# Loading x in eight pieces and normalising in eight groups of four tiles

### What does this kernel compute?

```python
def _layernorm(x, axis=-1, eps=1e-05):
    m = jnp.mean(x, axis=axis, keepdims=True)
    v = jnp.var(x, axis=axis, keepdims=True)
    return (x - m) / jnp.sqrt(v + eps)
...
xn = _layernorm(x, axis=-1)
x = x + _L0_attn_ref(xn, ...) + _L0_ffn_ref(xn, ...)
# attention: Q, K, V = xn W + b; softmax(Q K^T / 8) V; W_O
# ffn: scores = sigmoid(xn @ router_weight.T), top 8 of 32, experts, shared expert
```

### What does the change do?

SyncE loads x as eight pieces of four tiles (512 KB) instead of four of eight tiles. GpSimd works on eight groups of four tiles. VectorE measures group c (statistics and aggregation) and only then normalises group c - 1. The number of tiles, the operations on each and all that follows are the same.

```diff
-        x_loaded = m.sems("x_loaded", 4)
+        x_loaded = m.sems("x_loaded", NC)
...
-            for g in range(4):
-                sp.dma_start(x_sb[:, g * XG:(g + 1) * XG, :],
-                             io["x"][g * XG * P:(g + 1) * XG * P, :].rearrange("(t p) d -> p t d", p=P)
-                             ).then_inc(x_loaded[g], 16)
+            for c in range(NC):
+                sp.dma_start(x_sb[:, c * TPC:(c + 1) * TPC, :],
+                             io["x"][c * CH:(c + 1) * CH, :].rearrange("(t p) d -> p t d", p=P)
+                             ).then_inc(x_loaded[c], 16)
...
-            for g in range(4):
-                tiles = slice(g * XG, (g + 1) * XG)
-                wait_apart(pool, moments_done, g + 1, pool_waits)
+            for c in range(NC):
+                tiles = slice(c * TPC, (c + 1) * TPC)
+                wait_apart(pool, moments_done, c + 1, pool_waits)
                 nc.gpsimd.tensor_scalar(veps[:, tiles], moments[:, tiles, 1], EPS, None, ALU.add
                                         ).then_inc(pool_step, 1)
-                wait_apart(pool, pool_step, g + 2, pool_waits)
+                wait_apart(pool, pool_step, c + 2, pool_waits)
                 nc.gpsimd.tensor_tensor(rstd[:, tiles], veps[:, tiles], minus_half[:, tiles], ALU.pow
                                         ).then_inc(rstd_done, 1)
...
-            for g in range(4):
-                tiles = range(g * XG, (g + 1) * XG)
-                dve.wait_ge(x_loaded[g], 16)
+            def measure(c):
+                tiles = range(c * TPC, (c + 1) * TPC)
+                dve.wait_ge(x_loaded[c], 16)
                 for t in tiles:
                     last = nc.vector.bn_stats(stats[:, t, :], x_sb[:, t, :])
                 last.then_inc(stats_done, 1)
-                dve.wait_ge(stats_done, g + 1)
+                dve.wait_ge(stats_done, c + 1)
                 for t in tiles:
                     last = nc.vector.bn_aggr(moments[:, t, :], stats[:, t, :])
                 last.then_inc(moments_done, 1)
-                dve.wait_ge(moments_done, g + 1)
-                dve.wait_ge(rstd_done, g + 1)
-                for t in tiles:
+
+            def normalise(c):
+                dve.wait_ge(moments_done, c + 1)
+                dve.wait_ge(rstd_done, c + 1)
+                for t in range(c * TPC, (c + 1) * TPC):
                     last = nc.vector.tensor_scalar(xn[:, t, :], x_sb[:, t, :], moments[:, t, 0:1],
                                                    rstd[:, t:t + 1], ALU.subtract, ALU.mult)
-                    if t % TPC == TPC - 1:
-                        last.then_inc(xn_done, 1)
+                last.then_inc(xn_done, 1)
+
+            measure(0)
+            for c in range(1, NC):
+                measure(c)
+                normalise(c - 1)
+            normalise(NC - 1)
```

More of the change, by code:

```diff
@@ L167, in project_and_route @@
         block = stack.enter_context(nc.Block())
-        XG = NT // 4
         ZR = SLOTS // P // 4
```

### Where does the old version spend its time?

One profiled execution on the slowest core, in us unless ns is written; L12 is line 12 of the kernel. 1 busy time (PEld: TensorE's weight loads), 2 busy tenths in 40 slices (PEclk: granted clock), 3 DMA queues, 4 the chain that ended last, 5 costly groups with the idle time before them and its releaser, 6 DMA issues.

```text
span 3147.0 us, 53899 instructions
## 1 busy us (share of the span) xinstructions
PE 3072.5 (98%) x13443; PEld 1593.1 (51%) x13444; DVE 2625.1 (83%) x2773; ACT 1965.5 (62%) x3797; POOL 2099.5 (67%) x2148
## 2 busy tenths in 40 slices
PE   7999999999899999999999999999999999999998
PEld 3355444565455555555555554455555555555553
DVE  7711444334999999999999998999999999999995
ACT  4511420244677777777777776777777777777775
POOL 4877773011577777777777776677777777777776
PEclk9999999999899999999999999999999999999999
DMA  8921887665888898899888888988888888888887
GB/s 310 359 93 38 305 276 178 200 226 198 218 214 208 220 220 222 221 219 228 218 215 219 220 212 209 248 217 220 223 221 219 229 216 221 212 221 218 208 214 181
DMA packets 318996, 685.52 MB, mean 218 GB/s; under 512 B 120749, under 2 KB 170680, under 8 KB 318544
## 3 DMA queue, kind: packets, MB, share of 16 engines
q1 hardware_dynamic: 289744, 626.48, 75.7%
q0 software_dynamic: 29184, 58.22, 5.8%
HBM read 198.37 MB, written 159.51 MB: 114 GB/s over the span
## 4 chain that ended last, share of the span: by engine, by line
PE 69%; DMA 2%; DVE 1%; SPq 1%; issue 1%; ACT 0%; POOL 0%; ACTq 0%; POOLq 0%
PE ea_ps L1136 28%; PE ea_ps L1168 26%; PE ea_ps L1183 9%; PE ea_ps L1149 6%; SPq L960 1%; DMA ea_moved<-ea_blocks 1%; DVE ea_half_max L1263 1%; DVE ea_blocks L1280 1%; DMA out<-ahead_acc 0%; SPq L813 0%; ACT ea_prob L1218 0%; ACT ea_scaled L1230 0%; DVE ea_neg_max L1268 0%; SPq L820 0%; SPq L943 0%
## 5 line engine op out<-in xcount | busy, mean ns | idle before, releaser
L1218 ACT ACTIVATE ea_prob<-ea_ps,ea_neg_max 128x1024 f32<-128x1024 f32 x1024 | 1150.4, 1123 | 319.4 <-DVE ea_neg_max L1268 290.8
L1263 DVE TENSOR_REDUCE ea_half_max<-ea_ps 128x1 f32<-128x1024 f32 x1024 | 1202.0, 1215 | 20.4 <-PE ea_ps L1136 18.9
L1280 DVE STREAM_TRANSPOSE ea_blocks<-ea_prob 128x1792 f32<-128x1792 f32 x512 | 1042.8, 2037 | 3.5 <-DMA ea_moved<-ea_blocks 1.8
L1077 POOL COPY ea_moved<-ea_blocks 32x1792 f32<-32x1792 f32 x512 | 857.4, 1675 | 147.1 <-DVE ea_blocks L1280 51.2
L1136 PE MATMUL ea_ps<-ahead_k_hl,ahead_q_hh 128*128 128x512 f32 x2048 | 853.6, 417 | 20.1 <-ACT ea_prob L1218 19.8
L1168 PE MATMUL ea_ps<-ea_moved,ea_v 128*64 128x512 f32 x3584 | 859.9, 593 | 5.5 <-DMA ea_moved<-ea_blocks 5.5
L1136 PE MATMUL ea_ps<-ahead_k_hl,ahead_q_ll 128*128 128x512 f32 x2048 | 808.3, 395 | 0.0
L1092 POOL TENSOR_TENSOR ahead_acc<-ahead_acc,ea_scaled 128x256 f32<-128x256 f32 x512 | 376.2, 735 | 227.7 <-ACT ea_scaled L1230 103.2
L1168 PEld LDWEIGHTS ea_ps<-ea_moved,ea_v 128*64 128x64 f32 x3584 | 261.6, 137 | 352.6 <-issue 297.1
L1230 ACT ACTIVATE ea_scaled<-ea_ps,ea_inv 128x256 f32<-128x256 f32 x512 | 242.9, 474 | 312.0 <-PE ea_ps L1183 309.2
L1136 PEld LDWEIGHTS ea_ps<-ahead_k_hl,ahead_q_hh 128*128 128x128 f32 x2048 | 387.8, 189 | 94.2 <-ACT ea_prob L1218 28.3
(11 more groups left out here) (112 smaller groups left out, 2561.4 us busy)
## 6 DMA issues: line engine op xcount, KB each, us to landing
ea_moved<-ea_blocks SPq DMA_DIRECT2D x1536, 224.0 KB, 6.1
ahead_k_hl<-k_parts SPq DMA_DIRECT2D x64, 512.0 KB, 8.0
ahead_q_hh<-q_parts SPq DMA_DIRECT2D x128, 256.0 KB, 4.7
ahead_q_ll<-q_parts SPq DMA_DIRECT2D x128, 256.0 KB, 6.2
xbuf<-pr_zeros SPq DMA_DIRECT2D x32, 512.0 KB, 3.9
q_parts<-pr_part_hi SPq DMA_DIRECT2D x64, 256.0 KB, 2.4
q_parts<-pr_part_lo SPq DMA_DIRECT2D x64, 256.0 KB, 2.6
k_parts<-pr_part_hi SPq DMA_DIRECT2D x64, 256.0 KB
```

The costliest lines, as they stand in the source:

```text
L1077: nc.gpsimd.tensor_copy(moved[r * 32:(r + 1) * 32, parity, r, :, :, :], blocks[r * 32:(r + 1) * 32, parity, r, :, :, :]).then_inc(diag_don ...
L1218: nc.scalar.activation(prob[:, i % 2, half * 1024:(half + 1) * 1024], ps[:, banks[0]:banks[1], :].rearrange("p b c -> p (b c)"), ACT.Exp, ...
L1263: nc.vector.tensor_reduce(half_max[:, i % 2, half:half + 1], ps[:, banks[0]:banks[1], :], AX.XY, ALU.max).then_inc(max_step, 1)
L1280: nc.vector.transpose(blocks[:, parity, :, j, :, :].rearrange("p c t k -> p t c k"), prob[:, (s["s"] - 1) % 2, 0:MOVED * P].rearrange("p ( ...
```

### How fast was the old version?

| | |
|---|---|
| median of three runs | 3151.83 us (3149.22 to 3153.5) |
| the profiled execution's own time | 3148.62 us |
| its span | 3147.0 us |
| TensorE busy in the span | 98% |
| VectorE, ScalarE, GpSimd busy | 83%, 62%, 67% |
| mean granted TensorE clock | 0.994 |
| bytes moved per second, 0 to 7 us | 200 GB/s |
| the same, 7 to 14 us | 352 GB/s |
| VectorE starts on x | 7.14 us |
| first projection on TensorE | 48.87 us |

### Did it help?

Run time stayed within half a per cent, down by 0.25%.

| | before | after |
|---|---|---|
| median of ten runs | 3151.97 us (3149.22 to 3158.02) | 3145.07 us (3141.28 to 3149.63) |
| ratio, with 95% interval | | 0.9975 (0.9967 to 0.9984) |
| profiled execution's own time | 3148.62 us | 3145.00 us |
| its span | 3147.0 us | 3143.4 us |

The kernel is faster by 0.25%, about 7.9 us by the ratio, between 5.0 and 10.4 by its interval; the two medians differ by 6.9 us. One later execution of the kernel before took 4985.81 us at a mean granted clock of 0.575; it is counted in no median or ratio here. The two spans differ by only 3.6 us.

What follows compares the result with a forecast made beforehand. One chain (load, VectorE norm, TensorE logits, first projection) bounds the first 49 us; TensorE's 3.22 us per chunk becomes the pace, projections start at about 40.2 instead of 48.87, 8.7 us off: 3143.3 us, between 3138.5 and 3148.5.

Steps and rivals of the forecast that it cites:

- the start of routing: After the norm: bias addition of 8.69 us moves from 39.92 to about 31.5, so routing starts at about 40.2 us.
- The main cause of the gain: Norm on VectorE: without four waits for GpSimd's root, 8.8 us, a group of four tiles takes 3.0 us.
- VectorE's side: Norm: VectorE starts at about 5.6 us, waits about 0.5 first and 0.9 last, is done at about 31 to 32.
- The shift of the pace to TensorE: Turning and logits: TensorE's 3.22 us per chunk exceeds VectorE's 3.0, so TensorE becomes the pace.
- The mis-sized term: TensorE's chunks: last starts at 13.9 + 6 x 3.22 = 33.2 us instead of 41.87, projections 7.0 us later.
- The gain kept afterwards: After first projection: 8.7 us stays off, DMA engines nearly idle from 40 to 49 us; some tenths may go.
- The way to a slower kernel: Load of x: eight pieces land nearly together at about 16 us, stage ends 2 us later, 3154 us; slower 0.03.

### Why was the prediction right, and which term of it was off?

**What was expected and what came.** The forecast was 3143.3 us, between 3138.5 and 3148.5, with the first projection and the start of routing 8.7 us sooner. Measured were 3145.07 us and a first projection at 41.18 instead of 48.87 us, 7.69 sooner. The kernel took 0.9975 (0.9967 to 0.9984) of the time before, a gain of 5.0 to 10.4 us, so the whole time does not tell a gain of 7.7 us from one of 8.7, and the steps are judged by the events in the traces.

**The main cause of the gain.** Before the change VectorE stood idle four times, 8.8 us in all, for GpSimd to turn the variances into roots, and TensorE stood idle behind it. Taking the statistics of the next group in that time removes the waits: 0.3 us of them is left. That this is what pays was shown by parts. With the eight loads and eight groups kept but each group normalised straight after its own statistics, eight waits of together 12.3 us came back, the first projection fell back to 49.25 us, and the kernel took 0.9995 (0.9984 to 1.0005) of the time before. With the look-ahead alone, on four loads and four groups, the first projection came at 44.27 us and the kernel took 0.9980 (0.9971 to 0.9990). So the look-ahead gives 4.6 us of the 7.7, and the finer groups and loads give the other 3.1 only on top of it. Of those 3.1, the load in eight pieces is 1.0 us: with four loads back in the full change the first projection came at 42.21 instead of 41.18. These shares come from one profile of each kernel, and a second profile of the kernel before had its first projection 1.7 us later.

**VectorE's side: right in direction, too cautious.** The forecast had VectorE start at 5.6 us, with a first wait of 0.5 and a last one of 0.9, and finish at 31 to 32. It started at 5.28, had no first wait and a last one of 0.35, and finished at 29.8. GpSimd's power of four tiles took 1.05 us where that of eight had taken 1.68, and the forecast had kept the full 2.2 us of wait for the smaller group; with each group of four normalised straight after its own statistics the wait was 1.5 to 1.6. The earlier start brought the second chunk to TensorE at 13.21 us, where the forecast had it at 13.9. The earlier end moved nothing, since VectorE no longer set the pace.

**The shift of the pace to TensorE: right.** The forecast held that TensorE, with 3.22 us per chunk, would take over from VectorE's 3.0, so that VectorE's greater gain (10.1 us) would not come through. From the third chunk on the chunks followed at 3.22 us, and the last started at 34.19. Routing, which the forecast tied to the end of the bias addition as well, waited for the scores alone: the addition ran from 29.81 to 38.50 us, and routing started at 41.14, 7.69 us sooner than before (48.83).

**The mis-sized term.** The forecast counted 3.22 us for each of six steps from the second chunk to the last, 13.9 + 6 x 3.22 = 33.2. The first of these steps took 4.87 us, which is 1.65 more; the rest of the sum was 0.7 early (the second chunk came at 13.21, not 13.9), and together that is the 1.0 us by which 41.18 lies behind the forecast of 40.2. In that step a row of eight transposes took 1.94 us and the first four logit matmuls 3.07, which is 242 and 768 ns for each on the mean, against 136 and 475 once TensorE had been at work for a while, and the 3.22 us had been read from a stretch at the higher rate. In a second profile of the same kernel the step took 5.42 us. The rows to see it stood in the trace before (timeline rows, then a stretch whose third number from the right is the granted clock):

```profile
14.29 3.41 PE L498 MATMUL pr_ps<-keep_ident,pr_xn 128*128 128x128 f32 x16 [14.29 <-DVE pr_xn L358]
...
32.00 3.07 PE L478 MATMUL pr_ps<-pr_xnT,pr_wr 128*32 128x512 f32 x4
```

```profile
32.00:34.00 2.00, 2.00 (x4) 0.54 (x4) 2.00 (x8) 0.59 (x1) 0.00 (x0) 0.50 1.02 418
```

The first sixteen transposes took 213 ns each there, and in the stretch with the granted clock at 0.50 the logit matmuls took the same 768 ns on the mean. With 34 extra transposes run by TensorE while it had nothing to do, the step fell to 2.90 us and the first projection came at 39.18 instead of 41.18. So TensorE was at its lower level, 1.2 GHz, when the first rows came, having done nothing before them, and that cost 2.0 us at the first projection. At the higher level this step is shorter than 3.22 us, since no scores are turned back in it yet (0.36 us in each later step). The 2.0 us did not reach the end of the kernel: at the last scatter the kernel with the extra transposes had no lead left over the kernel after (504.82 against 504.77 us).

The Trainium skill, in "TensorE: Matmul & The Clock Gate", section "What's actually happening", says that the throttled state is the default and that activity releases it. The runs agree: the first logit matmuls behind an idle start were the slow ones, 768 ns, and those behind 34 transposes were not, 475 ns.

**The gain kept afterwards: right, with one thing unseen.** The forecast expected the lead to be kept because the DMA engines were idle just ahead of the first stores. They still were (4 GB/s from 42 to 44 us and 0 from 44 to 46, the first store issued at 45.82), and the lead was kept: 7.69 us at the first projection, 7.70 at the first scatter, 7.60 at the last, 7.56 at the start of the attention. In the profiled pair it then fell to 4.77 us at the attention's last maximum. A second profile of the kernel before had an attention of 2340.53 us, where the first had 2337.07 and the two of the kernel after 2339.86 and 2340.00; over eight profiles of six kernels it lay between 2336.91 and 2342.92 us, and two kernels with the look-ahead were among the shortest (2337.15 and 2336.91). So a short attention in the profiled execution of before accounts for the shrinking lead; a cost of the change is not needed for it, though two profiles of each kernel do not exclude one of about a microsecond. In the second profile of the kernel after 2.0 us of the lead went earlier, between the last scatter and the first expert's load, a time that lay between 20.3 and 23.0 us over the same eight profiles. The timed runs, 0.9975 and in a repeat 0.9978, are 7.9 and 6.9 us, in line with 7.7.

**A thing the forecast did not have: the clock falls in the kernel before.** In one profile of the kernel before the granted clock fell to 0.50 once, around 32 to 34 us; in a second one twice, around 24 to 26 and 40 to 42. The falls around 32 and 24 us cost the first projection about a tenth of a microsecond at most: VectorE had the rows of the seventh chunk ready only at about 38.6 us (half of a pass of 2.68 us that began at 37.21), and TensorE took them up at 38.65 and 38.73 us. The one around 40 us met the last two chunks, where TensorE sets the pace: the last step took 4.88 us instead of 3.22, and the first projection came at 50.61 us instead of 48.87. In both profiles of the kernel after the record shows no fall before the first projection, and that came at 41.18 and 41.94. Against the second profile of before the lead is 9.4 us, against the first 7.7. Whether such falls come often enough to add to the gain of the median is not shown.

**The way to a slower kernel.** The forecast named pieces that share the DMA engines and land together at about 16 us. They landed in turn: VectorE waited for x once, until 5.28 us, and never after that. The Trainium skill, in "DMA: Bandwidth & Descriptors", section "Bandwidth", advises transfers of 1 MiB or more for three quarters of the peak rate, on measurements of transfers issued from GpSimd. With eight behind one another on SyncE's queue the traces show no clear loss from halving them: over four profiles each, the rate from 7 to 14 us was 352 to 359 GB/s with pieces of 512 KB and 350 to 354 with those of 1 MB, and from 5 to 10 us 340 to 361 and 347 to 361.

### What carries over to other kernels?

When an engine waits on a short detour through another one, count how many of its own instructions could run in that time, and put the next group's first half there; only then do finer groups and finer loads pay, since they add waits as well. After each wait that is removed ask which engine sets the pace next, and take its step from a stretch in the same state of the clock as the one it will run in: a first step behind an idle TensorE took 4.87 us here where 2.90 would have done. For a gain of a quarter of a per cent compare the same events in both traces and the medians of many runs, not two spans.

### What did the runs show of the hardware?

- The granted clock of the profile reads 1.00 from 10 to 18 us in the kernel after, while a transpose takes 242 ns and a logit matmul 768 on the mean, the durations of the stretch recorded at 0.50 in the kernel before. There the durations showed the lower level and the printed clock did not. Four logit matmuls took 3.07 us in that profile and 3.62 in a second one of the same kernel, against 1.90 later.
- In the two profiles of the kernel before the granted clock fell to 0.50 three times, soon after TensorE had waited for rows for 1.66, 1.95 and 1.63 us, at other places in the two. A wait of 2.81 us in the first of them was followed by no fall, nor was one of 1.99 us in the kernel with the extra transposes.
- GpSimd's power on 128x4 values took 1.05 us and on 128x8 1.68 us: an estimate from the two is 0.42 us fixed and 0.16 for each column.
- The attention stage, the same in all kernels here, took 2336.91 to 2342.92 us over eight profiles, and 3.5 us apart in two of the same kernel; the time from the last scatter to the first expert's load lay between 20.3 and 23.0 us.
